# The down projection of a 17-expert gated FFN: three float32r products of rounded halves, or one plain float32 matmul

## The chip, the cores and the metric

The kernel runs on the 8 cores of one Trainium2 chip. Each core takes one of the eight sequences of 1024 tokens with 256 features and works through the whole layer on its own; no core waits for another. The metric is the device time in microseconds (us) of the slowest core. Lower is better.

## The reference

Per sequence the layer is an attention block and a mixture-of-experts FFN, each wrapped in layer norms and a residual. Cut to what matters here:

```python
x = x + _layernorm(_L0_attn_ref(_layernorm(x), W1, b1, W2, b2))     # 16 heads, causal
x = x + _layernorm(_L0_ffn_ref(_layernorm(x), ...))

def _L0_ffn_ref(x, gate_w, expert_bias, w_gate, w_up, w_down, shared_...):
    ...                                                # combine: top 8 of 16 experts
    hg = jnp.einsum('bsd,eid->bsei', x, w_gate)
    hu = jnp.einsum('bsd,eid->bsei', x, w_up)
    h = jax.nn.silu(hg) * hu
    ye = jnp.einsum('bsei,edi->bsed', h, w_down)       # the down projection
    y = jnp.einsum('bsed,bse->bsd', ye, combine)
    g = jnp.einsum('bsd,id->bsi', x, shared_gate_w)
    u = jnp.einsum('bsd,id->bsi', x, shared_up_w)
    return y + jnp.einsum('bsi,di->bsd', jax.nn.silu(g) * u, shared_down_w)
```

All tensors are float32. All 16 experts are computed for every token and weighted by `combine`, so with the shared expert there are 17 experts of 256 x 256 weights: gate, up and down.

## The kernel before

A core holds its tokens as two tiles of 512 (`NT` = 2, `TILE` = 512), a tile as four blocks of 128 (`SUB` = 4), and the 256 features as two chunks of 128 (`KC` = 2). The program has one hand-written instruction stream for each engine: TensorE (PE), VectorE (DVE), ScalarE (ACT), GpSimd (POOL) and SyncE (SP), which only issues DMAs. The streams are tied by semaphores. Two lists set the order on every engine: `ATTENTION` (lines 131 to 227, a planner that puts steps at chosen distances) and `EXPERTS` (lines 230 to 255), which each engine walks in turn, doing its own part of every step.

Almost all matmuls go through `three_products` (L268 to L275). Both operands were split before into a rounded upper half and the rest, both of type float32r, and three matmuls add up hi x hi, hi x lo and lo x hi in PSUM. The profile books all of them on L274.

The expert part runs over `ORDER`, 34 pairs (expert w, token tile t). For pair n:
- PE, `products` (L1187): 2 halves k of the hidden features, gate and up, 2 chunks, 3 products: 24 matmuls of 512 columns.
- ACT and DVE, step "hidden": ACT takes the tanh (L1009), DVE makes `h` from it in two operations (L779, L781), ACT rounds `h` to `hh` (L1013), DVE takes the rest `hl` = `h` - `hh` (L785). Each of these works on 128 x 512 and runs twice for a pair.
- PE, `down` (L1201): 4 blocks of tokens, 2 chunks, 3 products: 24 matmuls of 256 columns, with `hh`, `hl` as the stationary operand (128 x 128) and the halves of the down weights as the moving one. It stands after the `products` of the next pair.
- DVE, `accumulate` (L788): adds the four blocks, weighted, to `y` (L801).

The weights of an expert come by one DMA of 768 KB into one of two stage buffers (`load_expert`, L542). They are split into halves in four places of `k_stack` (`WBUF` = 4), which the attention's keys leave free. For the first four experts DVE does it during the attention (`split`, L755: a cast L760 and a subtraction L762 for each of gate, up and down); for the other 13 POOL does it (`split`, L638: L644 and L648), once the last `down` of the expert four before has been done. SP loads the next expert into a stage buffer when all three parts of the last one in it have been split (L579 and L583). SP's queue also carries the attention's small transfers: the rows of the maxima (L565) and the parts of the inverse sums (`spread_parts`, L545 to L550), and everything on it is issued in order.

The attention's product of probabilities and values (L1174) is the one place where the kernel before multiplies plain float32 operands: for each of 48 blocks of keys 4 matmuls, one per head, each on its own 32 columns of the PE array (`col`, L1173 to L1176). The transposes (L1028) also take plain float32 operands.

## Time and profile before

| | us |
|---|---|
| median of 2 runs | 551.45 |
| the two runs | 550.86, 552.04 |
| span of the profiled execution, slowest core (core 3) | 548.5 |
| spans of the other cores in it | 544.3 to 546.0 |
| PE busy in the span | 496.3 (90%) |
| DVE, ACT, POOL busy | 357.1, 201.7, 176.2 |

The span goes from the first to the last instruction of the core. The profiled execution has no device time of its own beside this span; the median of the two runs lies 2.95 us above it, which is the work of starting and ending around the span. Busy PE time is modelled at its ends: a matmul is shown until its last result is out, while the next one starts earlier, so the step from one start to the next, not the duration shown, is what a matmul costs in a stream. PEld is the load of the stationary operand, shown apart.

### The profile page before, as it was taken

The numbers are of one execution on the slowest core, as the hardware profiler recorded it, in microseconds if no ns is written. First come the engines' busy times: TensorE is split into PE (matmuls) and PEld (weight loads), VectorE is DVE, ScalarE is ACT, GpSimd is POOL, SyncE is SP. The second block draws the span as 40 slices with busy tenths as digits, with TensorE's granted clock in tenths as the row PEclk, the third lists the DMA queues.
The fourth block names the chain that finished last, engine by engine and source line by source line (L and its number), as shares of the span: only waits on it lengthen the run. The fifth ranks groups of instructions, "written<-read, shape, count | busy, mean of one in ns | idle before, by whom it ended". The sixth has DMA issues, their size and how long they took to land.

```text
span 548.5 us, 7805 instructions; the slowest of 8 cores (544.3 to 548.5 us)
## 1 busy us (share of the span) xinstructions
PE 496.3 (90%) x2940; PEld 375.3 (68%) x2940; DVE 357.1 (65%) x715; ACT 201.7 (37%) x365; POOL 176.2 (32%) x199
## 2 busy tenths in 40 slices
PE   0589993999999989999999999999999999999992
PEld 0367652455554744469878888888888888888882
DVE  0656982448997594436758756667666576675666
ACT  2542130755456267842423222222222223222223
POOL 1898000111311141221403883255522455310002
PEclk9989996999999999999999999999999999999996
DMA  7037895300200010300000221111011110000002
GB/s 176 13 77 134 226 123 59 119 3 4 60 4 3 2 43 19 117 3 1 2 0 2 77 97 59 57 59 44 14 59 59 59 59 0 1 2 0 1 0 76
DMA packets 13916, 26.22 MB, mean 48 GB/s; under 512 B 5388, under 2 KB 8088, under 8 KB 13880
## 3 DMA queue, kind: packets, MB, share of 16 engines
q1 hardware_dynamic: 13192, 24.74, 18.2%
q10 hardware_dynamic: 432, 0.92, 0.7%
q0 software_dynamic: 256, 0.08, 0.3%
q8 instruction: 23, 0.38, 0.3%
q14 instruction: 13, 0.11, 0.1%
HBM read 21.23 MB, written 4.19 MB: 46 GB/s over the span
## 4 chain that ended last, share of the span: by engine, by line
PE 79%; DVE 8%; DMA 6%; ACT 2%; issue 2%; SPq 2%; POOL 1%; ACTq 0%; POOLq 0%
PE banks L274 55%; PE banks L1078 12%; PE banks L1174 6%; DMA k_stack<-qk_scratch 4%; PE banks L1080 2%; DMA x<-in_x 2%; DVE max L855 2%; PE banks L1056 1%; SPq L531 1%; PE banks L1028 1%; DVE probs L801 1%; ACT probs L987 1%; ACT normed L317 1%; DVE norm_x_stats L746 0%; SPq L565 0%
## 5 line engine op out<-in xcount | busy, mean ns | idle before, releaser
L274 PE MATMUL banks<-xT_hi,k_stack 128*128 128x512 f32 x544 | 176.6, 396 | 1.0 <-issue 0.8
L855 DVE TENSOR_REDUCE max<-banks 128x1 f32<-128x512 f32 (+3 forms) x160 | 93.8, 627 | 41.9 <-PE banks L1080 30.9
L274 PEld LDWEIGHTS banks<-xT_hi,k_stack 128*128 128x128 f32 x544 | 102.3, 188 | 24.7 <-issue 1.7
L987 ACT ACTIVATE probs<-banks 128x512 f32<-128x512 f32 (+2 forms) x160 | 82.5, 559 | 88.0 <-PE banks L1080 73.0
L274 PE MATMUL banks<-xT_lo,k_stack 128*128 128x512 f32 x272 | 107.5, 395 | 0.0
L274 PEld LDWEIGHTS banks<-k_stack 128*128 128x128 f32 x816 | 101.9, 190 | 4.3 <-DVE k_stack L785 0.9
L274 PE MATMUL banks<-k_stack 128*128 128x256 f32 x816 | 103.2, 283 | 0.7 <-DVE k_stack L785 0.7
L1009 ACT ACTIVATE probs<-banks 128x512 f32<-128x512 f32 x68 | 40.6, 599 | 162.4 <-PE banks L274 162.3
L779 DVE SCALAR_TENSOR_TENSOR probs<-probs,banks 128x512 f32<-128x512 f32 x68 | 46.7, 686 | 82.0 <-ACT probs L1009 81.9
L644 POOL TENSOR_TENSOR k_stack<-w_stage,one 128x512 fp32r<-128x512 f32 x39 | 44.7, 1147 | 114.1 <-PE banks L274 114.1
L1078 PE MATMUL banks<-k_stack,q_stack 128*128 128x512 f32 (+2 forms) x192 | 70.1, 414 | 11.1 <-DMA k_stack<-qk_scratch 9.0
L1078 PE MATMUL banks<-q_stack,k_stack 128*128 128x512 f32 (+2 forms) x192 | 70.9, 419 | 1.7 <-DVE max L855 1.3
L274 PEld LDWEIGHTS banks<-xT_lo,k_stack 128*128 128x128 f32 x272 | 51.2, 188 | 10.9
L1013 ACT ACTIVATE k_stack<-probs 128x512 fp32r<-128x512 f32 x68 | 42.7, 628 | 35.7 <-DVE probs L781 35.7
L801 DVE SCALAR_TENSOR_TENSOR probs<-banks,combine,probs 128x256 f32<-128x256 f32 x128 | 53.0, 476 | 2.4 <-PE banks L274 2.4
L1078 PEld LDWEIGHTS banks<-q_stack,k_stack 128*128 128x128 f32 x192 | 37.1, 198 | 25.5 <-DVE max L855 9.5
L1078 PEld LDWEIGHTS banks<-k_stack,q_stack 128*128 128x128 f32 x192 | 37.5, 199 | 24.0 <-issue 14.2
L648 POOL TENSOR_TENSOR k_stack<-w_stage,k_stack 128x512 fp32r<-128x512 f32 x39 | 50.8, 1302 | 3.0
L785 DVE TENSOR_TENSOR k_stack<-probs,k_stack 128x512 fp32r<-128x512 f32 x68 | 49.0, 722 | 3.0
L781 DVE SCALAR_TENSOR_TENSOR probs<-probs,banks 128x512 f32<-128x512 f32 x68 | 46.7, 687 | 2.3
L1174 PE MATMUL banks<-probs,v 128*32 128x512 f32 (+3 forms) x384 | 41.0, 500 | 2.4 <-ACT probs L987 1.7
L631 POOL DMA_DIRECT2D sums<-attn_raw x8 | 5.9, 741 | 81.7 <-ACT attn_raw L1001 81.7
(118 smaller groups left out, 437.1 us busy)
## 6 DMA issues: line engine op xcount, KB each, us to landing
w_stage<-in_w SPq DMA_DIRECT2D x17, 768.0 KB, 4.2
q_stack<-qk_scratch SPq DMA_DIRECT2D x12, 128.0 KB, 6.8
k_stack<-qk_scratch SPq DMA_DIRECT2D x6, 256.0 KB, 17.2
x<-in_x SPq DMA_DIRECT2D x2, 512.0 KB, 12.0
qk_scratch<-qk_hi SPq DMA_DIRECT2D x4, 256.0 KB, 6.9
qk_scratch<-qk_lo SPq DMA_DIRECT2D x4, 256.0 KB, 7.0
out<-x SPq DMA_DIRECT2D x4, 256.0 KB, 2.2
w_stage<-in_w ACTq DMA_DIRECT2D x1, 768.0 KB, 8.0
```

What stands on the lines that cost most here:

```text
L274: last = pe.matmul(out, a(c), b(c), start=(c == 0 and n == 0), stop=(c == chunks - 1 and n == 2))
L644: pool.tensor_tensor(wh[:, r, a].rearrange("p c n -> p (c n)"), es_[w % STAGES][:, a].rearrange("p c n -> p (c n)"), one[:].broadcast_to(( ...
L648: pool.tensor_tensor(wl[:, r, a], es_[w % STAGES][:, a], wh[:, r, a].bitcast(F32), ALU.subtract).then_inc(s_el, 1)
L779: dve.scalar_tensor_tensor(v[:, k], th[:, k], 1.0, ps_g[:, k], ALU.add, ALU.mult).then_inc(s_g, 1)
L781: dve.scalar_tensor_tensor(h[:, r, k], v[:, k], 0.5, ps_u[:, k], ALU.mult, ALU.mult).then_inc(s_h, 1)
L785: dve.tensor_tensor(hl[:, r, k], h[:, r, k], hh[:, r, k].bitcast(F32), ALU.subtract).then_inc(s_hl, 1)
L801: dve.scalar_tensor_tensor(y[:, t, s], ps_y(t)[:, s], combine[:, t, s, w - 1:w], y[:, t, s], ALU.mult, ALU.add).then_inc(s_acc, 1)
L855: dve.tensor_reduce(m[:, par[0]:par[-1] + 1, pr, i % SUB], heads(step, par, 0, seen(n, i, part)), AX.X, ALU.max).then_inc(s_mx, 1)
L987: act.activation(pt[:, key % PROBS, 2 * pr + par[0]:2 * pr + par[-1] + 1, 0:w], heads(step, par, wide - w, wide), ACT.Exp, scale=float(DH) ...
L1013: act.activation(hh[:, n % 2, k], h[:, n % 2, k], ACT.Copy).then_inc(s_hh, 1)
L1078: last = pe.matmul(o, lhs(par), rhs(par), start=True, stop=mask_at is None)
L1174: last = pe.matmul(po[hd * SLOT:(hd + 1) * SLOT, TILE - w:TILE], vs[:, j, col:col + SLOT], pt[:, key % PROBS, hd, 0:w], start=j == 0, stop ...
```

## The change

`down` multiplies the float32 values themselves. Its stationary operand is `h` as DVE writes it, its moving operand is the down weights as they were loaded, so a pair has 8 matmuls (4 blocks x 2 chunks) in the program in place of 24. `hh` and `hl`, the two ACT and two DVE operations of each pair that made them, and the split of the down weights (4 casts and 4 subtractions on DVE, 26 operations on POOL) are gone. The down weights are moved instead by a DMA from the stage buffer to their place in `k_stack`, 256 KB for each of the 17 experts, issued by SP.

```diff
+        wd = wh[:, :, 2].bitcast(F32)
...
+                def move_down(w):
+                    sp.wait_ge(s_es[w % STAGES], 16 * (w // STAGES + 1))
+                    sp.dma_start(wd[:, w % WBUF], es_[w % STAGES][:, 2]).then_inc(s_wd, 16)
+                def next_expert(w):
+                    sp.wait_ge(s_wd, 16 * (w + 1))
+                    sp.wait_ge(s_el, 2 * (w + 1))
+                    load_expert(w + STAGES)
...
                     if step.kind == "split" and step.args[1] == 2:
                         w, _ = step.args
-                        sp.wait_ge(s_el, 3 * (w + 1))
-                        load_expert(w + STAGES)
+                        freed = max(n for n, (g, _) in enumerate(HALVES) if g * HG <= 3 * w + 2)
+                        sp.wait_ge(s_pv, key_count(freed + 1))
+                        move_down(w)
+                        next_expert(w)
                 spread_parts(NH - 1)
-                for w in range(WBUF + STAGES, NW):
-                    sp.wait_ge(s_el, 3 * (w - STAGES + 1))
-                    load_expert(w)
+                for w in range(WBUF, NW):
+                    sp.wait_ge(s_yp, SUB * (last_use[w - WBUF] + 1))
+                    move_down(w)
+                    if w + STAGES < NW:
+                        next_expert(w)
+                    else:
+                        sp.wait_ge(s_wd, 16 * (w + 1))
...
-                    for a in range(3):
+                    for a in range(2):
...
+                        after(dve, s_yp, SUB * (n - 1))
                         dve.scalar_tensor_tensor(h[:, r, k], v[:, k], 0.5, ps_u[:, k], ALU.mult, ALU.mult
                                                  ).then_inc(s_h, 1)
-                    for k in range(KC):
-                        dve.wait_ge(s_hh, KC * n + k + 1)
-                        dve.tensor_tensor(hl[:, r, k], h[:, r, k], hh[:, r, k].bitcast(F32), ALU.subtract
-                                          ).then_inc(s_hl, 1)
...
-                    if step.kind == "split":
+                    if step.kind == "split" and step.args[1] < 2:
                         split(*step.args)
...
-                        for k in range(KC):
-                            act.wait_ge(s_h, KC * n + k + 1)
-                            after(act, s_yp, SUB * (n - 1))
-                            act.activation(hh[:, n % 2, k], h[:, n % 2, k], ACT.Copy).then_inc(s_hh, 1)
...
-                    pe.wait_ge(s_hl, KC * (n + 1))
+                    pe.wait_ge(s_h, KC * (n + 1))
+                    pe.wait_ge(s_wd, 16 * (w + 1))
...
                     for s in range(SUB):
                         tok = slice(s * P, (s + 1) * P)
-                        three_products(pe, ps_y(t)[:, s], lambda c: hh[:, b, c, tok], lambda c: hl[:, b, c, tok],
-                                              lambda c: wh[:, r, 2, c], lambda c: wl[:, r, 2, c], KC).then_inc(s_yp, 1)
+                        for c in range(KC):
+                            last = pe.matmul(ps_y(t)[:, s], h[:, b, c, tok], wd[:, r, c], start=c == 0, stop=c == KC - 1)
+                        last.then_inc(s_yp, 1)
```

On PE, the last row of the `products` of a pair, the `down` of the pair before, and the first rows of the next `products`, somewhere in the middle of the expert part, before (`xT_hi` and `xT_lo` are the halves of the activations, `k_stack` holds the weights and `hh`, `hl`):

```order
L274 MATMUL banks<-xT_lo,k_stack 128x512
L274 MATMUL banks<-xT_hi,k_stack 128x512
L274 MATMUL banks<-k_stack 128x256 x24
L274 MATMUL banks<-xT_hi,k_stack 128x512
L274 MATMUL banks<-xT_lo,k_stack 128x512
```

and after (`probs` holds `h`):

```order
L274 MATMUL banks<-xT_lo,k_stack 128x512
L274 MATMUL banks<-xT_hi,k_stack 128x512
L1222 MATMUL banks<-k_stack,probs 128x256 x8
L274 MATMUL banks<-xT_hi,k_stack 128x512
L274 MATMUL banks<-xT_lo,k_stack 128x512
```

The block of 24 has become one of 8; the products around it stand as they were.

On SP, the end of the attention, with what each DMA waits for, before (`expert_w_lo` counts the parts that have been split):

```order
L565 DMA q_stack<-neg_max 1x8x128 x3
L543 DMA w_stage<-in_w 128x1536 [waits expert_w_lo]
L550 DMA inverse_by_head<-inverse_parts 4x32x16 [waits spread,inverse_parts]
L550 DMA inverse_by_head<-inverse_parts 4x32x16 x2
L543 DMA w_stage<-in_w 128x1536 [waits expert_w_lo]
L550 DMA inverse_by_head<-inverse_parts 4x32x16 [waits spread,inverse_parts]
L550 DMA inverse_by_head<-inverse_parts 4x32x16 x2
L543 DMA w_stage<-in_w 128x1536 [waits expert_w_lo] x11
```

and after (L547 is `move_down`):

```order
L575 DMA q_stack<-neg_max 1x8x128 x3
L547 DMA k_stack<-w_stage 128x512 [waits expert_w_loaded0,values]
L542 DMA w_stage<-in_w 128x1536 [waits expert_w_lo,w_down_moved]
L560 DMA inverse_by_head<-inverse_parts 4x32x16 [waits spread,inverse_parts]
L560 DMA inverse_by_head<-inverse_parts 4x32x16 x2
L547 DMA k_stack<-w_stage 128x512 [waits expert_w_loaded1,values]
L542 DMA w_stage<-in_w 128x1536 [waits expert_w_lo,w_down_moved]
L560 DMA inverse_by_head<-inverse_parts 4x32x16 [waits spread,inverse_parts]
L560 DMA inverse_by_head<-inverse_parts 4x32x16 x2
L547 DMA k_stack<-w_stage 128x512 [waits expert_w_loaded0,y_products]
L542 DMA w_stage<-in_w 128x1536 [waits expert_w_lo,w_down_moved]
```

Every load of an expert now has the move of a down weight ahead of it, and waits until it has landed; the small transfers of the inverse sums stand behind both.

On DVE, the split of the third and fourth expert at the end of the attention, before (the cast L760 and subtraction L762, L768 is the inverse of the sums, L772 the scaling by it):

```order
L772 TENSOR_TENSOR attn_raw<-attn_raw,banks 128x512
L760 CAST k_stack<-w_stage 128x512
L762 TENSOR_TENSOR k_stack<-w_stage,k_stack 128x512
L760 CAST k_stack<-w_stage 128x512
L762 TENSOR_TENSOR k_stack<-w_stage,k_stack 128x512
L760 CAST k_stack<-w_stage 128x512
L762 TENSOR_TENSOR k_stack<-w_stage,k_stack 128x512
L768 RECIPROCAL inverse<-sums 128x16
```

and after:

```order
L788 TENSOR_TENSOR attn_raw<-attn_raw,banks 128x512
L776 CAST k_stack<-w_stage 128x512
L778 TENSOR_TENSOR k_stack<-w_stage,k_stack 128x512
L776 CAST k_stack<-w_stage 128x512
L778 TENSOR_TENSOR k_stack<-w_stage,k_stack 128x512
L784 RECIPROCAL inverse<-sums 128x16
```

One cast and one subtraction of each expert are gone; nothing else moves there.

## Rows read from the trace of the kernel before

**Rows 1.** The page, the chain that ended last, shares by engine and by line.
```profile
PE 79%; DVE 8%; DMA 6%; ACT 2%; issue 2%; SPq 2%; POOL 1%; ACTq 0%; POOLq 0%
```

**Rows 2.** Two stretches of the expert part: busy us of each engine, granted clock.
```profile
core 3: us, PE busy (x) PEld busy (x) DVE busy (x) ACT busy (x) POOL busy (x), PEclk, DMA share, GB/s
300.00:340.00 40.00, 40.00 (x232) 35.03 (x231) 28.58 (x52) 11.65 (x20) 27.34 (x23) 1.00 0.25 79
460.00:500.00 40.00, 40.00 (x232) 35.03 (x231) 25.81 (x45) 11.73 (x20) 12.52 (x11) 1.00 0.00 1
```

**Rows 3.** Timeline, 400 to 414 us: one down, the products behind it, the next down.
```profile
403.80 3.05 PEld L274 LDWEIGHTS banks<-k_stack 128*128 128x128 f32 x24
404.03 3.03 PE L274 MATMUL banks<-k_stack 128*128 128x256 f32 x24
...
406.89 0.40 PE L274 MATMUL banks<-xT_hi,k_stack 128*128 128x512 f32 x1
...
412.49 1.71 PE L274 MATMUL banks<-k_stack 128*128 128x256 f32 x13
```

**Rows 4.** The page, groups of instructions: the plain float32 products of the attention.
```profile
L1174 PE MATMUL banks<-probs,v 128*32 128x512 f32 (+3 forms) x384 | 41.0, 500 | 2.4 <-ACT probs L987 1.7
```

**Rows 5.** The chain in order of time: these products at 512 and at 256 columns.
```profile
164.19 0.99 PE banks L1174 x8
...
190.98 0.57 PE banks L1174 x8
```

**Rows 6.** Timeline of PE at 191 us: these products at 256 columns, one by one.
```profile
190.50 0.48 PE L1078 MATMUL banks<-k_stack,q_stack 128*128 128x512 f32 x1
190.91 0.42 PE L1174 MATMUL banks<-probs,v 128*32 128x256 f32 x4
...
191.15 0.40 PE L1174 MATMUL banks<-probs,v 128*32 128x256 f32 x4
191.47 0.38 PE L1078 MATMUL banks<-q_stack,k_stack 128*128 128x256 f32 x1
```

**Rows 7.** Timeline at 273 us: eight plain float32 transposes, first of them, next down.
```profile
272.80 0.27 PE L1028 MATMUL banks<-ident,normed 128*128 128x128 f32 x1
...
272.80 1.04 PE L1028 MATMUL banks<-ident,normed 128*128 128x128 f32 x8
...
273.59 3.11 PE L274 MATMUL banks<-k_stack 128*128 128x256 f32 x24
```

**Rows 8.** Timeline, 262 to 284 and 524 to 548 us: starts behind a wait.
```profile
263.88 3.03 PE L274 MATMUL banks<-k_stack 128*128 128x256 f32 x24
...
267.12 0.48 PE L274 MATMUL banks<-xT_hi,k_stack 128*128 128x512 f32 x1 [0.21 <-DVE probs L781]
...
277.68 0.41 PE L274 MATMUL banks<-xT_hi,w_hi 128*16 128x512 f32 x1 [0.98 <-DVE xT_lo L752]
...
530.93 3.02 PE L274 MATMUL banks<-k_stack 128*128 128x256 f32 x24
...
534.61 3.14 PE L274 MATMUL banks<-k_stack 128*128 128x256 f32 x24 [0.66 <-DVE k_stack L785]
```

**Rows 9.** The page, groups that the change removes or cuts; one long subtraction on DVE.
```profile
L1013 ACT ACTIVATE k_stack<-probs 128x512 fp32r<-128x512 f32 x68 | 42.7, 628 | 35.7 <-DVE probs L781 35.7
...
L785 DVE TENSOR_TENSOR k_stack<-probs,k_stack 128x512 fp32r<-128x512 f32 x68 | 49.0, 722 | 3.0
...
137.44 1.66 DVE L762 TENSOR_TENSOR k_stack<-w_stage,k_stack 128x512 fp32r<-128x512 f32 x1
```

**Rows 10.** SP's issues at the end of the attention; times to landing of 256 KB.
```profile
229.46 0.49 SPq L543 DMA_DIRECT2D w_stage<-in_w  x1
241.51 1.75 SPq L550 DMA_DIRECT2D inverse_by_head<-inverse_parts  x3
...
k_stack<-qk_scratch SPq DMA_DIRECT2D x6, 256.0 KB, 17.2
...
out<-x SPq DMA_DIRECT2D x4, 256.0 KB, 2.2
```

More of the change, by code:

```diff
@@ L374, in build @@
         wh, wl = weights[:, :, 0], weights[:, :, 1]
-        hh, hl = (ks[:, H - HG + 2 * part:H - HG + 2 * part + 2].rearrange("p b (c n) -> p b c n", c=KC)
-                  for part in range(2))
+        wd = wh[:, :, 2].bitcast(F32)
         place_stage = stage[0:HG * DH, 1, 0:2 * PLACES * P]
@@ L459, in build @@
         s_eh, s_el = sem("expert_w_hi"), sem("expert_w_lo")
-        s_gu, s_th, s_g, s_h, s_hh, s_hl = (sem(n) for n in (
-            "hidden_products", "tanh", "gated", "hidden", "hidden_hi", "hidden_lo"))
+        s_gu, s_th, s_g, s_h = (sem(n) for n in ("hidden_products", "tanh", "gated", "hidden"))
+        s_wd = sem("w_down_moved")
         s_yp, s_acc, s_ob, s_out = sem("y_products"), sem("accumulated"), sem("out_done"), sem("out_stored")
@@ L646, in split @@
                                            one[:].broadcast_to((P, KC * D)), ALU.mult).then_inc(s_eh, 1)
-                        pool.wait_ge(s_eh, 3 * w + a + 1)
+                        pool.wait_ge(s_eh, 2 * w + a + 1)
                         pool.tensor_tensor(wl[:, r, a], es_[w % STAGES][:, a], wh[:, r, a].bitcast(F32), ALU.subtract
@@ L760, in split @@
                     dve.tensor_copy(wh[:, w, a], es_[w % STAGES][:, a]).then_inc(s_eh, 1)
-                    dve.wait_ge(s_eh, 3 * w + a + 1)
+                    dve.wait_ge(s_eh, 2 * w + a + 1)
                     dve.tensor_tensor(wl[:, w, a], es_[w % STAGES][:, a], wh[:, w, a].bitcast(F32), ALU.subtract
@@ L1191, in products @@
                         banks_free(LAST_USES)
-                    pe.wait_ge(s_el, 3 * (w + 1))
+                    pe.wait_ge(s_el, 2 * (w + 1))
                     pe.wait_ge(s_x1l, KC * (t + 1))
```

## The prediction

> **What bounds the kernel now.** I read the chain of waits first, then the busy time by stretches, then the timeline of the expert part. The chain that ended last is 79% PE [rows 1]. In two stretches of 40 us taken from the expert part PE is busy in all 40.00 of them, at a granted clock of 1.00, that is the 2.4 GHz level, while DVE is busy in 29 and 26, ACT in 12 and POOL in 27 and 13 [rows 2]. So the expert part runs at the pace of PE's own instructions: work taken off DVE, ACT or POOL there returns nothing by itself, and what a down costs on PE enters the end 34 times. The reader should see in the timeline that it is the step between starts that counts: a down starts at 404.03, the next products at 406.89, so 24 matmuls cost 2.86 us, 0.119 each, although each is shown for longer; its weight loads run alongside [rows 3]. The products take from 406.89 to 412.49, 5.60 us, 0.233 a matmul [rows 3], and they don't change.
>
> **The new down, on PE.** Its operation, plain float32 with a full 128 x 128 stationary operand and 256 moving columns, is not in the trace, so I bound it by the two plain float32 operations that are. First, the number: the program issues 48 x 4 = 192 matmuls on probabilities and values, and the trace has 384 [rows 4]: each plain float32 matmul is run as two, each with a weight load of its own. I call one of them a pass. So the 8 matmuls of a down are 16 passes. Second, the length of a pass. Four heads run side by side on 32 array columns each, and a block with its two passes takes 0.99 us at 512 columns and 0.57 at 256 [rows 5]: 0.42 for 256 columns more, 0.21 for each pass. That is twice what 256 columns of float32r cost (0.119). At 256 columns the first pass of the four starts at 190.91, the second at 191.15: 0.24 us [rows 6], of which about 0.02 is the stagger of four starts (the four are shown for 0.42 and 0.40 us, one alone for 0.40 and 0.38 by the same view). The transposes use the full array as the new down does: eight of 128 columns are shown for 1.04 us, one for 0.27, so seven steps take 0.77 and one 0.11 [rows 7]: 0.22 for 256 columns. I take 0.22, from the operation with the full array; 0.21 (the slope alone) and 0.24 are the ends.
> 16 passes x 0.22 = 3.52 us, against 2.86: 0.66 more for a down, x 34 = **+22.4 us**. The ends give 3.36 (+17.0) and 3.84 (+33.3).
>
> Passing between float32r and plain float32 may cost something at both ends of a down. Into the attention's products it took 0.41 where the float32r matmul alone takes 0.23, with a wait for ACT in it, so at most 0.18; out of them 0.32 where a pass takes 0.24, so 0.08 [rows 6]; from the transposes into a float32r down nothing (1.04 - 0.27 = 0.77 for seven steps, and the down's record follows at 273.59) [rows 7]. A gain is excluded, since nothing runs before its operands are there. I take 0.04 for both ends of a down together, near the full-array row: **+1.4 us**, between 0 and 8.8 (34 x 0.26).
>
> On this point the Trainium skill, page "FP8 and Floating Point Precision", section "TensorE Precision Notes", says that true float32 takes four passes through the array (high by high, high by low and so on) where the reduced form takes one. By that rule a down has 8 x 4 passes of 256 columns against 24, and with 256 columns at 0.119 us as in the float32r rows it would be 3.81 us, +32 us in all; the trace agrees with the count of four (two matmuls, each at twice the time per column) and puts the columns a little cheaper, so it stays inside the ends above.
>
> **What the change takes away.** Per pair it removes two ACT operations of 0.63 us and two DVE operations of 0.72 us, 68 of each, 42.7 and 49.0 us in all [rows 9]. The cover of PE hides nearly all of that, and what is late next is PE itself. Where PE does wait for these engines, it gains:
> - At the end the last down can't follow at once: 530.93 + 2.86 = 533.79, but it goes on at 534.61, released by L785 [rows 8]. 0.82 us, gone, since `h` is ready two operations earlier and the down ahead is longer.
> - Early in the expert part the wait at 267.12 is 0.38 (263.88 + 2.86 = 266.74) and the one at 277.68 is 1.23 (273.59 + 2.86 = 276.45) [rows 8]. Both are behind DVE (L781, then L752 behind two L785). DVE loses 1.4 us of work there and PE comes 0.7 later, so I count both as gone: 1.6 us.
> - In the attention DVE and PE take turns. The down's third of the split is four casts and four subtractions, one of the latter 1.66 us long in the middle of the maxima [rows 9]. I count 1.0 us; 0 to 2.1 (that subtraction and the cast ahead of it) are the ends.
> Together **-3.4 us**, between 0 and -4.5.
>
> **The added waits.** SP now waits for the values of a finished half, for the moved weights and for two split parts before it loads the next expert, and the small transfers stand behind that. The move is not in the trace; transfers of 256 KB land in 2.2 us (output rows) to 17.2 us (stacks) [rows 10]. A move has long rows like the output, so I take 2.2. During the attention SP waited before as well, for DVE's third part, which is now gone. The tightest place is the last: the load of 229.46 moves behind one landing, and the next transfer is due at 241.51 [rows 10]; 2.2 fits into those 12 us, 17.2 would put 5 us on the norm of the last half. I take 0, with 0 to 5 us as ends. In the expert part a moved weight is needed three experts, some 50 us, after it is issued, so PE's new wait is over before it is reached; DVE's wait for the down two before is as well, since that down stands ahead of the products DVE works on. POOL's split becomes a third shorter, off the path: 0.
>
> **The sum.** Against the profiled span: 548.5 + 22.4 + 1.4 - 3.4 = 568.9 us. The median of the two runs is 2.95 above the span, and what lies around it doesn't change: **571.9 us**, 3.7% above 551.45. With the ends of the pass, the passing and the gains: 548.5 + 17.0 + 0 - 4.5 + 2.95 = 564.0, and 548.5 + 33.3 + 8.8 - 0 + 2.95 = 593.6.
>
> **Rivals.**
> 1. *The weight load of each next matmul is exposed.* For: behind the second pass of the attention's products the next instruction starts 0.32 us later, not 0.24 [rows 6]. Against: there the next one uses another part of the array, and inside a matmul the second pass's load is hidden; behind the transposes, too [rows 7]. If every matmul paid it, a pair of passes would cost 0.56 (190.91 to 191.47), a down 8 x 0.56 = 4.48, 34 x 1.62 = +55 us: 548.5 + 55 - 3.4 + 2.95 = 603 us. The Trainium skill speaks for this one: page "TensorE: Matmul & The Clock Gate", section "The mechanism", says that weight loads overlap matmuls in flight only when they are on other row groups. By that rule all loads of a down would show already now; the trace disagrees for float32r, where 24 loads run alongside 24 matmuls in 3.05 us [rows 3].
> 2. *Faster: a plain pass runs at the float32r pace.* The place is the same, 16 passes in a down. If a pass of 256 columns with the full array cost 0.119, a down would cost 1.91 and the kernel 34 x 0.95 = 32.3 us less: 548.5 - 32.3 - 3.4 + 2.95 = 516 us. It decides below 2.86 / 16 = 0.179 us a pass. For: only the count of instructions, 16 against 24. Against: both plain float32 operations of the trace take twice the time per column [rows 5, 7].
> 3. *No difference: DVE and ACT set the pace more than PE's busy time shows,* and what they lose pays for the passes. The kernel would need some 20 us back from waits. For: DVE is busy in up to 29 of 40 us [rows 2]. Against: PE shows no idle time there, and the waits I find add up to 3.4 us. It would end near 555.
>
> **How the numbers follow.** The sum above: 76%. Rival 1, whole or in part: 15%. Rival 2: 3%. Rival 3: 3%. A late transfer on SP's queue, or another wait on top: 3%. The likeliest gives 572 us; its own ends are 564 and 594, of which I drop the far one, where three bad ends meet. The range 562 to 594 holds the first case and a part of the first rival. About 2% is what a measurement of this kernel can tell from no change, so slower begins at 562.5: all of the first case, the first rival and the late transfer but for a small part, 93%. Faster by over 2% is rival 2 alone, 3%; within 2% is rival 3 with the low tail, 4%.
>
> **What would show it.** Right: 544 records of plain float32 matmuls in the downs (34 x 16), starts 0.22 us apart, a down of about 3.5 us, PE still without idle time from 285 us on, the last down without a wait, moves landing in a few us, and the products at 5.60. Wrong: steps of 0.12 (rival 2), every other step near 0.32 (rival 1), idle PE behind a moved weight, or an expert part that is not 34 x 0.7 us longer.

## The result and the profile after

The changed kernel takes 565.86 us (median of 2 runs, 565.17 and 566.55) against 551.45: a ratio of 1.0279, with a 95% interval of 1.0196 to 1.0362. The lower end of that interval lies under the 2% that can be told from no change, so this pair of runs alone leaves it open. A later comparison with five runs of the same kernel gave 1.0303, 1.028 to 1.0325 (the last experiment below), and by that it is slower by more than 2%. 571.9 was predicted, 562 to 594 the range; the way and the range hold, the likeliest value is 6 us too long. The span of the slowest core, here core 7, is 563.1 us, against 548.5.

The groups of the page of the changed kernel (busy us, mean ns of one, then idle time ahead), with the products of the attention that [rows 4] showed of before and the moves in the list of DMA issues (KB each, us from issue to landing):

```profile
PE 84%; DMA 5%; DVE 5%; SPq 2%; ACT 2%; issue 1%; POOL 1%; ACTq 0%; POOLq 0%
...
L1222 PE MATMUL banks<-k_stack,probs 128*128 128x256 f32 x544 | 122.7, 379 | 0.0
L1222 PEld LDWEIGHTS banks<-k_stack,probs 128*128 128x128 f32 x544 | 103.1, 190 | 15.4 <-issue 0.2
L1182 PE MATMUL banks<-probs,v 128*32 128x512 f32 (+3 forms) x384 | 41.0, 500 | 2.4 <-ACT probs L999 1.7
k_stack<-w_stage SPq DMA_DIRECT2D x17, 256.0 KB, 2.3
```

The down stands there with 544 matmuls, 34 x 16: each of the 8 that the program issues has run as two passes. No idle time stands before them (0.0), and PE's share of the chain that ended last has gone from 79% [rows 1] to 84%. The 17 moves land in 2.3 us.

The same two stretches as in [rows 2], busy us of each engine, granted clock, share of the DMA engines:

```profile
core 7: us, PE busy (x) PEld busy (x) DVE busy (x) ACT busy (x) POOL busy (x), PEclk, DMA share, GB/s
300.00:340.00 40.00, 40.00 (x179) 33.40 (x178) 20.01 (x36) 5.37 (x9) 15.13 (x13) 1.00 0.29 100
460.00:500.00 40.00, 40.00 (x178) 33.27 (x177) 18.88 (x35) 5.37 (x9) 9.25 (x8) 1.00 0.04 14
```

PE is busy in all of both, as before, and at the same granted clock of 1.00, the 2.4 GHz level. DVE has fallen from 29 and 26 us to 20 and 19, ACT from 12 to 5, POOL from 27 and 13 to 15 and 9. None of that returns time here.

One pair of the steady part, timeline of PE (start, us shown) and the weight loads beside it; it answers to [rows 3]:

```profile
346.76 3.44 PEld L1222 LDWEIGHTS banks<-k_stack,probs 128*128 128x128 f32 x16
347.00 3.62 PE L1222 MATMUL banks<-k_stack,probs 128*128 128x256 f32 x16
350.26 0.58 PE L274 MATMUL banks<-xT_hi,k_stack 128*128 128x512 f32 x1
350.68 0.39 PE L274 MATMUL banks<-xT_lo,k_stack 128*128 128x512 f32 x1
...
356.04 1.24 PE L1222 MATMUL banks<-k_stack,probs 128*128 128x256 f32 x5
```

A pair goes from 347.00 to 356.04, 9.04 us, where before it took 412.49 - 404.03 = 8.46: 0.58 more. The first product shows how a start can mislead: it is booked at 350.26 and shown for 0.58, where the others of its kind have 0.40. The next product gives the step that counts: 350.68 - 347.00 = 3.68 is the 16 passes and one product, and with a product at 0.233 [rows 3] the passes take 3.45, that is 0.216 each. By that the first product would start at 350.45, 0.19 later than it is booked. The 16 loads run inside that time.

The early expert part, the downs in the timeline of PE, where before there were waits of 0.38 and 1.23 behind two downs [rows 8]:

```profile
262.78 3.62 PE L1222 MATMUL banks<-k_stack,probs 128*128 128x256 f32 x16
...
272.69 3.62 PE L1222 MATMUL banks<-k_stack,probs 128*128 128x256 f32 x16
```

Neither these nor the matmuls behind them show idle time of PE now.

The end. First DVE before, beside the last two of [rows 8] (the last subtractions L785, the accumulations L801, and L295 and L301, the statistics of the norm that follows), then the changed kernel, where L813 is the accumulation and L798 makes `h`:

```profile
533.08 1.47 DVE L785 TENSOR_TENSOR k_stack<-probs,k_stack 128x512 fp32r<-128x512 f32 x2
534.48 1.65 DVE L801 SCALAR_TENSOR_TENSOR probs<-banks,combine,probs 128x256 f32<-128x256 f32 x4
536.05 1.39 DVE L295 BATCH_NORM_STATS2 norm_y_stats<-probs 128x6 f32<-128x256 f32 x4
537.48 0.38 DVE L301 BATCH_NORM_AGGREGATE norm_y_meanvar<-norm_y_stats 128x2 f32<-128x6 f32 x4
537.77 1.63 DVE L801 SCALAR_TENSOR_TENSOR probs<-banks,combine,probs 128x256 f32<-128x256 f32 x4
```

```profile
546.02 7.07 PE L1222 MATMUL banks<-k_stack,probs 128*128 128x256 f32 x32
547.57 0.69 DVE L798 SCALAR_TENSOR_TENSOR probs<-probs,banks 128x512 f32<-128x512 f32 x1
548.18 0.87 DVE L813 SCALAR_TENSOR_TENSOR probs<-banks,combine,probs 128x256 f32<-128x256 f32 x2
549.67 0.87 DVE L813 SCALAR_TENSOR_TENSOR probs<-banks,combine,probs 128x256 f32<-128x256 f32 x2 [0.63 <-PE banks L1222]
552.19 1.81 DVE L813 SCALAR_TENSOR_TENSOR probs<-banks,combine,probs 128x256 f32<-128x256 f32 x4
```

The last two downs are one block of 32 passes: the 0.82 us of wait between them is gone. But the end did not hang on that wait. Before, DVE worked from the subtractions to the last accumulation without a pause, each row starting within 0.1 us of where the one ahead ends, and that accumulation ended at 539.40, 1.65 after PE (534.61 + 3.14 = 537.75): DVE's own queue set the end. Now DVE waits for PE (0.63 at 549.67), and ends at 554.00, 0.91 after it (546.02 + 7.07 = 553.09).

**Where the time went.** When the expert part begins differs by up to 5 us between the cores of one run (231.6 to 236.3 us after the span's start, in the changed kernel), so I compare the medians of the eight cores, piece by piece, worked out from the starts of the downs in the traces. The piece of 28 pairs is the same on all eight cores of a run to 0.01 us.

| us, median of 8 cores | before | after | difference |
|---|---|---|---|
| start of the span to the first products of the expert part | 234.60 | 234.20 | -0.40 |
| from there to the first down | 11.78 | 11.78 | 0 |
| first to fifth down (4 pairs) | 44.32 | 44.68 | +0.36 |
| fifth to last but one (28 pairs) | 236.89 | 253.31 | +16.42 |
| last but one down to the end | 17.58 | 17.07 | -0.51 |
| span | 545.17 | 561.02 | +15.85 |

The steady piece gives the price of a pair: 236.89 / 28 = 8.460, 253.31 / 28 = 9.047, that is +0.586. Over 34 pairs it is +19.9. What the other pieces fall short of it are the gains: 0.36 - 4 x 0.586 = -2.0 in the first four pairs, -0.51 - 2 x 0.586 = -1.7 at the end, and -0.4 in the attention. 19.9 - 2.0 - 1.7 - 0.4 = 15.8.

### The profile page after: what moved, and what is told of

The parts are those of the page before. It is cut to its first block, busy times and chain, and to the rows that moved or that the text cites. A ratio compares the mean times of both kernels' runs of the same rounds, so it can differ in the third digit from the quotient of the medians.

```text
span 563.1 us, 7138 instructions; the slowest of 8 cores (558.4 to 563.1 us)
## 1 busy us (share of the span) xinstructions
PE 514.6 (91%) x2668; PEld 380.3 (68%) x2668; DVE 309.0 (55%) x639; ACT 162.1 (29%) x297; POOL 140.2 (25%) x173
## 4 chain that ended last, share of the span: by engine, by line
PE 84%; DMA 5%; DVE 5%; SPq 2%; ACT 2%; issue 1%; POOL 1%; ACTq 0%; POOLq 0%
PE banks L274 39%; PE banks L1222 21%; PE banks L1086 12%; PE banks L1182 6%; DMA k_stack<-qk_scratch 4%; PE banks L1088 2%; DMA x<-in_x 2%; DVE max L867 2%; PE banks L1064 1%; SPq L530 1%; PE banks L1036 1%; ACT probs L999 1%; SPq L575 0%; PE banks L1106 0%; DVE xT_lo L703 0%
## 5 line engine op out<-in xcount | busy, mean ns | idle before, releaser
L274 PE MATMUL banks<-xT_hi,k_stack 128*128 128x512 f32 x544 | 182.1, 406 | 0.8 <-issue 0.8
L1222 PE MATMUL banks<-k_stack,probs 128*128 128x256 f32 x544 | 122.7, 379 | 0.0
L1222 PEld LDWEIGHTS banks<-k_stack,probs 128*128 128x128 f32 x544 | 103.1, 190 | 15.4 <-issue 0.2
L813 DVE SCALAR_TENSOR_TENSOR probs<-banks,combine,probs 128x256 f32<-128x256 f32 x128 | 55.7, 477 | 21.1 <-PE banks L1222 21.0
L660 POOL TENSOR_TENSOR k_stack<-w_stage,one 128x512 fp32r<-128x512 f32 x26 | 27.0, 1040 | 160.2 <-PE banks L1222 160.2
L1086 PEld LDWEIGHTS banks<-k_stack,q_stack 128*128 128x128 f32 x192 | 37.5, 200 | 23.8 <-issue 14.2
L798 DVE SCALAR_TENSOR_TENSOR probs<-probs,banks 128x512 f32<-128x512 f32 x68 | 46.7, 687 | 2.4
L664 POOL TENSOR_TENSOR k_stack<-w_stage,k_stack 128x512 fp32r<-128x512 f32 x26 | 33.6, 1292 | 2.0
L1088 PE MATMUL banks<-mask,ident_bf 128*128 128x128 bf16 x128 | 30.0, 234 | 0.0
L1088 PE MATMUL banks<-maskT,ident_bf 128*128 128x128 bf16 x128 | 29.6, 231 | 0.0
```

The source lines that it names most:

```text
L274: last = pe.matmul(out, a(c), b(c), start=(c == 0 and n == 0), stop=(c == chunks - 1 and n == 2))
L664: pool.tensor_tensor(wl[:, r, a], es_[w % STAGES][:, a], wh[:, r, a].bitcast(F32), ALU.subtract).then_inc(s_el, 1)
L798: dve.scalar_tensor_tensor(h[:, r, k], v[:, k], 0.5, ps_u[:, k], ALU.mult, ALU.mult).then_inc(s_h, 1)
L813: dve.scalar_tensor_tensor(y[:, t, s], ps_y(t)[:, s], combine[:, t, s, w - 1:w], y[:, t, s], ALU.mult, ALU.add).then_inc(s_acc, 1)
L1086: last = pe.matmul(o, lhs(par), rhs(par), start=True, stop=mask_at is None)
L1088: last = pe.matmul(o[:, mask_at:mask_at + P], identb[:], m[:], start=False, stop=True)
```

## The experiments

In each the pieces are worked out as above (medians of eight cores). The ratios are to the kernel before, run beside it on the same chip; there it took 548.5 to 549.8 us (medians), against 551.45 above, so ratios and pieces can be compared between the experiments, and times only to some 3 us. All of them are edits of the changed kernel, unless it is said.

### The halves made again

The theory: PE's own passes set the time, and the work taken off ACT and DVE is worth something only where PE waited. Here ACT and DVE make `hh` and `hl` as before, and nothing reads them.

```diff
+                    for k in range(KC):
+                        dve.wait_ge(s_hh, KC * n + k + 1)
+                        dve.tensor_tensor(hl[:, r, k], h[:, r, k], hh[:, r, k].bitcast(F32), ALU.subtract
+                                          ).then_inc(s_hl, 1)
...
+                        for k in range(KC):
+                            act.wait_ge(s_h, KC * n + k + 1)
+                            after(act, s_hl, KC * (n - 1))
+                            act.activation(hh[:, n % 2, k], h[:, n % 2, k], ACT.Copy).then_inc(s_hh, 1)
```

> The changed kernel with the two ACT and two DVE operations of each pair back (the halves of h are made again, 68 + 68 operations), but nobody reads them. Theory (PE sets the pace; the freed work was covered): the 28 pairs from the fifth down to the last but one stay at 253.3 us; only the end grows by about 0.8, since the subtraction stands again ahead of the accumulation on DVE, and the first four pairs by up to 1; all in all 1 to 2 us above the changed kernel, 566 to 568. Rival (the removed operations paid for part of the passes all along): 0.1 to 0.3 us for every pair, 569 to 576.

Measured: 566.39 us, ratio 1.0324 (1.0302 to 1.0347). The 28 pairs take 253.30 (253.31), the first four 45.59 (44.68), the end 17.56 (17.07). Its two stretches and its end:

```profile
300.00:340.00 40.00, 40.00 (x178) 33.35 (x178) 24.73 (x44) 10.88 (x19) 16.29 (x15) 1.00 0.29 99
460.00:500.00 40.00, 40.00 (x178) 33.27 (x177) 24.40 (x45) 9.97 (x17) 9.24 (x8) 1.00 0.04 14
```

```profile
546.66 7.07 PE L1234 MATMUL banks<-k_stack,probs 128*128 128x256 f32 x32
548.81 1.47 DVE L805 TENSOR_TENSOR k_stack<-probs,k_stack 128x512 fp32r<-128x512 f32 x2
550.20 1.65 DVE L821 SCALAR_TENSOR_TENSOR probs<-banks,combine,probs 128x256 f32<-128x256 f32 x4
553.50 1.63 DVE L821 SCALAR_TENSOR_TENSOR probs<-banks,combine,probs 128x256 f32<-128x256 f32 x4
```

The halves are 91.7 us of work on ACT and DVE over the 34 pairs [rows 9], and in the 28 steady pairs they are worth nothing. They are worth 0.91 in the first four pairs and 0.49 at the end, where DVE ends 553.50 + 1.63 - (546.66 + 7.07) = 1.40 behind PE in place of 0.91. With the subtractions back, DVE's queue sets the end again, at 17.56 as before the change (17.58), though PE's last two downs are 2 x 0.586 = 1.17 longer. The rest of the gains, 2.0 + 1.7 - 1.4 = 2.3, comes without the removal of any of this work: 1.1 in the first pairs, where the longer downs fill time in which PE waited before, and 1.2 at the end, where their price is hidden behind DVE.

### The halves made and waited for

As above, and PE waits for `hl` ahead of a down, as before.

```diff
-                    pe.wait_ge(s_h, KC * (n + 1))
+                    pe.wait_ge(s_hl, KC * (n + 1))
```

> As the last, and the down waits for both halves as before the change. Theory: the steady 28 pairs stay at 253.3 us, since the halves are ready long before the down; the wait ahead of the last down and those of the first four pairs come back in part (0 to 1.5 us in all, less than the 2.4 us of before, because PE reaches them later): 566 to 569. Rival (the halves set the pace): a step over 9.05 us for every pair, 570 and more.

Measured: 566.42 us, ratio 1.0313 (1.0282 to 1.0343); all pieces of the expert part as in the last experiment to 0.01 us. The wait before the last down comes back in part:

```profile
547.70 7.40 PE L1234 MATMUL banks<-k_stack,probs 128*128 128x256 f32 x32
551.37 3.32 PEld L1234 LDWEIGHTS banks<-k_stack,probs 128*128 128x128 f32 x16 [0.47 <-DVE k_stack L805]
```

The last two downs take 7.40 in place of 7.07, and the second starts 551.37 - 547.70 = 3.67 after the first in place of 3.45, released by the subtraction. It costs nothing, since DVE's queue sets the end. Waiting for `h` in place of `hl` was no part of the gain by itself.

### The third part of the split back

POOL and DVE split the down weights again, into the place of the unread lower half, and SP loads an expert after three parts.

```diff
-                    sp.wait_ge(s_el, 2 * (w + 1))
+                    sp.wait_ge(s_el, 3 * (w + 1))
...
-                    for a in range(2):
+                    for a in range(3):
+                        hi = wh if a < 2 else wl
...
-                    if step.kind == "split" and step.args[1] < 2:
+                    if step.kind == "split":
```

> The changed kernel with the split of the down weights back (4 casts and 4 subtractions on DVE, 26 operations on POOL, into a place nobody reads), and SP waits for all three parts again. Theory: the expert part is unchanged (first four pairs 44.7, 28 pairs 253.3, end 17.1); the attention loses what it gained, 0.4 to 1.0 us: 566 to 567. Rival (the split was what the attention waited for): 2 us or more.

Measured: 566.57 us, ratio 1.0321 (1.0293 to 1.0349). POOL works half as much again in the first stretch (24.61 us in 40, against 15.13), PE stays at 40.00, and every piece of the expert part is that of the changed kernel to 0.01 us. So the split is free there. In the attention it is not. From the first scores to the expert part the cores of one run differ too much to tell (194.9 to 196.7 us in the changed kernel). But counted from the 25th of the matmuls that the profile shows as `banks<-q_stack,k_stack`, some 137 us ahead of the expert part and ahead of every split, they agree to 0.1 us. From there the medians of the five kernels that split three parts (before, this one, and the three below that are edits of the kernel before) are 137.78 or 137.79 us, and of the seven that split two 137.19 to 137.22. So the third part of the split costs 0.57 us, with the moves and waits of the changed kernel or without them. 0.37 of it appears some 98 us ahead of the expert part, just behind the long subtraction of [rows 9] (137.44 of 237.93 us, where the expert part begins), the rest some 33 us ahead.

### Half of a down

Only the first of the two chunks of hidden features is multiplied; the other half of every down is left out.

```diff
-                        for c in range(KC):
-                            last = pe.matmul(ps_y(t)[:, s], h[:, b, c, tok], wd[:, r, c], start=c == 0, stop=c == KC - 1)
+                        for c in range(1):
+                            last = pe.matmul(ps_y(t)[:, s], h[:, b, c, tok], wd[:, r, c], start=True, stop=True)
```

> The changed kernel with the first of the two chunks of hidden features alone in the down: it leaves out half of the sum, 8 passes in place of 16 for each pair. Theory (PE sets the pace, a pass costs 0.216): 34 x 8 x 0.216 = 58.8 us less, 507 us, a step of 7.33 us. Rival (another engine or a wait is close behind PE): a step over 7.4, 510 us and more.

Measured: 510.89 us, ratio 0.9295 (0.927 to 0.9319). PE's timeline:

```profile
405.19 1.89 PE L1222 MATMUL banks<-k_stack,probs 128*128 128x256 f32 x8
...
412.51 1.24 PE L1222 MATMUL banks<-k_stack,probs 128*128 128x256 f32 x5
```

A pair takes 7.32, as worked out: 9.047 - 7.320 = 1.727 for 8 passes, 0.216 each. Twice that, 3.454, is all that the new down costs by the other way (2.86 + 0.586 = 3.446), so nothing is left for passing between float32r and plain float32. The total missed by 4 us: the first four pairs take 40.62 and not 44.68 - 4 x 1.727 = 37.77, the end 16.18 and not 17.07 - 2 x 1.727 = 13.62. With shorter downs the waits for DVE are back at both ends: in the first pairs PE stands still for 1.4 and 0.7 us behind DVE's L798, which makes `h`, and L768, which makes `xT_lo`, and at the end DVE's last accumulation ends 2.8 us after PE, so that DVE's queue sets the end, at 16.18 without the halves. This is the other side of the 2.3 us above.

### Operands swapped

The weights become the stationary operand and `h` the moving one, 512 columns wide: 8 passes of 512 columns in place of 16 of 256. The sums come out with features and tokens exchanged.

```diff
-                    for s in range(SUB):
-                        tok = slice(s * P, (s + 1) * P)
+                    for o in range(KC):
+                        feat = slice(o * P, (o + 1) * P)
                         for c in range(KC):
-                            last = pe.matmul(ps_y(t)[:, s], h[:, b, c, tok], wd[:, r, c], start=c == 0, stop=c == KC - 1)
-                        last.then_inc(s_yp, 1)
+                            last = pe.matmul(ps[:, 4 + 2 * t + o], wd[:, r, c, feat], h[:, b, c], start=c == 0, stop=c == KC - 1)
+                        last.then_inc(s_yp, 2)
```

> The changed kernel with the operands of the down exchanged: the weights stand still and h moves, so a pair has 4 matmuls of 512 columns in the program, 8 passes; the result stands with features and tokens exchanged, so what is accumulated from it is another number, of the same size and at the same times. Theory (the price goes by columns, two cycles for each column and pass, and some 3 ns for a pass): 8 x 0.43 = 3.44 us, the same time within 0.5 us, 565 to 566. Rival (a fixed price for each pass, such as a weight load that isn't hidden, is a part of the 0.216): 8 passes cost clearly less than 3.45 us; with 0.05 us fixed it would be 0.4 us a pair, 552 us.

Measured: 564.05 us, ratio 1.0264 (1.0237 to 1.0292). PE's timeline:

```profile
346.99 3.60 PE L1222 MATMUL banks<-probs,k_stack 128*128 128x512 f32 x8
350.02 0.80 PE L274 MATMUL banks<-xT_hi,k_stack 128*128 128x512 f32 x1
350.66 0.39 PE L274 MATMUL banks<-xT_lo,k_stack 128*128 128x512 f32 x1
```

350.66 - 346.99 - 0.233 = 3.44, 0.43 a pass, and a pair takes 9.027, 0.02 less than with twice as many passes and loads. The price goes by columns; 8 passes fewer with their loads save 0.02 / 8 = 0.0025 us each. A weight load that shows (the first rival) would have been halved here.

### The move twice

SP moves every down weight a second time, into the place of the unread lower half, and everything that waited for one move waits for two.

```diff
+                    sp.dma_start(wl[:, w % WBUF, 2].bitcast(F32), es_[w % STAGES][:, 2]).then_inc(s_wd, 16)
...
-                    sp.wait_ge(s_wd, 16 * (w + 1))
+                    sp.wait_ge(s_wd, 32 * (w + 1))
...
-                    pe.wait_ge(s_wd, 16 * (w + 1))
+                    pe.wait_ge(s_wd, 32 * (w + 1))
```

> The changed kernel with every move of a down weight issued twice, the second to a place nobody reads, and all waits for both. Theory (the moves are off the path): 0 to 0.5 us, 565.5 to 566.5; each issue of SP a little later. Rival (the moves or SP's waits cost part of the 14.4 us): 2 us or more, seen as PE idle behind a moved weight or later small transfers in the attention.

Measured: 564.54 us, ratio 1.0286 (1.0262 to 1.0309). The pieces of the expert part are the same to 0.04 us, with the DMA engines at 0.35 in the first stretch in place of 0.29. SP at the end of the attention, in the changed kernel (start, us of the issue):

```profile
218.98 0.55 SPq L547 DMA_DIRECT2D k_stack<-w_stage  x1
222.22 0.33 SPq L542 DMA_DIRECT2D w_stage<-in_w  x1
225.79 1.84 SPq L560 DMA_DIRECT2D inverse_by_head<-inverse_parts  x3
227.74 0.52 SPq L547 DMA_DIRECT2D k_stack<-w_stage  x1
230.10 0.33 SPq L542 DMA_DIRECT2D w_stage<-in_w  x1
239.84 1.76 SPq L560 DMA_DIRECT2D inverse_by_head<-inverse_parts  x3
```

The load of an expert follows its move by 3.24 and 2.36 us, and the last small transfers are issued at 239.84, almost 10 us after the load ahead of them. With the second move the attention takes what it took, 137.21 us from the 25th matmul named above. The moves lie off the path, with room for a second one.

### Two products

An edit of the kernel before: of the three float32r products of a down the one with the rest of `h` is left out, so a down has 16 float32r matmuls, as many as the plain one has passes. ACT and DVE still make the halves.

```diff
-                        three_products(pe, ps_y(t)[:, s], lambda c: hh[:, b, c, tok], lambda c: hl[:, b, c, tok],
-                                              lambda c: wh[:, r, 2, c], lambda c: wl[:, r, 2, c], KC).then_inc(s_yp, 1)
+                        two_products(pe, ps_y(t)[:, s], lambda c: hh[:, b, c, tok],
+                                     lambda c: wh[:, r, 2, c], lambda c: wl[:, r, 2, c], KC).then_inc(s_yp, 1)
```

> The kernel before with the third product of the down left out (the rest of h times the upper half of the weights), the halves of h made and waited for as before: 16 float32r matmuls of 256 columns, as many records as the plain float32 down has. Theory (a plain pass costs twice a float32r matmul of the same columns): 8 x 0.119 = 0.95 us less for a pair than before, 34 x 0.95 = 32 us, less 1 to 2 us for waits at both ends that come out longer: 519 to 522. Rival (16 instructions cost what 16 instructions cost): near 566, or at least over 540.

Measured: 522.66 us, ratio 0.9499 (0.9467 to 0.953). The down and the product behind it:

```profile
405.65 2.07 PE L283 MATMUL banks<-k_stack 128*128 128x256 f32 x16
407.56 0.40 PE L274 MATMUL banks<-xT_hi,k_stack 128*128 128x512 f32 x1
```

407.56 - 405.65 = 1.91, 0.119 a matmul. For the same 16 loads, the same 16 x 256 columns and the same place, the plain passes take 3.45. This is the second rival's world, and the changed kernel does not live in it.

### The value rounded once

As the last one, and DVE writes `h` straight in the rounded type, so ACT's copy and DVE's subtraction go too. The rest of `h` is left out of the result.

```diff
-                        dve.scalar_tensor_tensor(h[:, r, k], v[:, k], 0.5, ps_u[:, k], ALU.mult, ALU.mult
+                        after(dve, s_yp, SUB * (n - 1))
+                        dve.scalar_tensor_tensor(hh[:, r, k], v[:, k], 0.5, ps_u[:, k], ALU.mult, ALU.mult
...
-                    pe.wait_ge(s_hl, KC * (n + 1))
+                    pe.wait_ge(s_h, KC * (n + 1))
```

> As the last, and DVE writes h rounded to float32r itself, so that the ACT copy and the DVE subtraction are gone; the rest of h is left out of the down altogether. Theory: PE sets the pace, so the steady step is that of the two products, 7.51 us, and the ends gain what the changed kernel gained there, 2 to 4 us: 516 to 519. Rival (with a shorter down DVE or ACT set the pace in the two products): 5 us or more below the two products.

Measured: 517.87 us, ratio 0.9427 (0.9405 to 0.9449). Against the last one the first four pairs lose 2.0 us (42.99 to 41.01), the end 1.4 (17.58 to 16.18), and a pair 0.025 (7.525 to 7.500). With downs this short the halves are worth 28 x 0.025 + 3.4 = 4.1 us, where beside the plain downs they were worth 1.4: the shorter PE's own work here, the more a late engine shows. The page shows it as idle time ahead of the downs, first with the halves, then without:

```profile
L283 PE MATMUL banks<-k_stack 128*128 128x256 f32 x544 | 70.7, 282 | 1.7 <-DVE k_stack L794 1.6
```

```profile
L283 PE MATMUL banks<-k_stack 128*128 128x256 f32 x544 | 70.6, 282 | 0.3 <-DVE k_stack L791 0.2
```

### One product

As the last one, with the rest of the down weights left out as well: 8 float32r matmuls to a down.

```diff
-                        two_products(pe, ps_y(t)[:, s], lambda c: hh[:, b, c, tok],
-                                     lambda c: wh[:, r, 2, c], lambda c: wl[:, r, 2, c], KC).then_inc(s_yp, 1)
+                        for c in range(KC):
+                            last = pe.matmul(ps_y(t)[:, s], hh[:, b, c, tok], wh[:, r, 2, c], start=c == 0, stop=c == KC - 1)
+                        last.then_inc(s_yp, 1)
```

> The kernel with h rounded once, and with one float32r product in the down: the rests of h and of the down weights are both left out of the sum (the rest of the weights is still made, unread). 8 matmuls of 256 columns for a pair. Theory (PE sets the pace, 0.117 to 0.119 a matmul): steady step 7.50 - 8 x 0.118 = 6.56 us, 34 x 0.94 = 32 us less, of which the first four pairs and the end keep 2 to 4 for waits as in the half of the down: 488 to 491 us. Rival (at a step of 6.56 the chain tanh, two DVE operations, down comes late): a step over 6.7, 495 and more.

Measured: 491.16 us, ratio 0.8946 (0.8928 to 0.8965). A pair takes 6.546, 0.954 less than with two products, 0.119 a matmul: the pace of PE holds down to here. This kernel and the last two are faster than both the kernel before and the changed one, and they pay for it with the rounding that they leave uncorrected.

### The changed kernel again

No edit; five runs, to settle the ratio.

> The changed kernel once more without any edit, in five rounds, to narrow the interval of its ratio (1.020 to 1.036 before). Theory (34 x 0.586 us on PE less about 4 us at both ends, with 0 to 1 in the attention): 15 to 16 us, a ratio of 1.027 to 1.030. Rival (the passes cost less in the median execution than in the profiled one): under 1.025.

Measured: 565.36 us, ratio 1.0303 (1.028 to 1.0325).

## Why the prediction held, and which terms were off

**What bounds the kernel: held in the steady part.** Taking the halves off ACT and DVE moved the 28 pairs by 0.01 us in 253; taking 8 passes off PE moved each pair by their full length. It did not hold at the end of the kernel, as the gains below show.

**The pass and the passing: right in kind, both a little too dear.** A down has 16 passes, as worked out. A pass takes 0.216 where 0.22 was taken from the transposes: 34 x (3.52 - 3.446) = 2.5 us too much. Passing between the types costs nothing where 0.04 a down was taken: 1.4 too much. The full-array row of the transposes [rows 7] had shown no cost at the one end, and the value was drawn away from it by the 0.08 behind the attention's products [rows 6]. There the next matmul also goes from a quarter of the array to the whole of it; a down does not, and it shows no such cost. Whether that step is what costs the 0.08, no run here shows. Together the price of a pair came out at 0.586, not 0.70, over 34 pairs 19.9 and not 23.8. This is the step that was mis-sized most.

**The gains: 4.1 by the table, taken as 3.4, the one at the end for a wrong reason.** The prediction priced the last two downs in full and took back the wait of 0.82 between them. Neither was right. With the halves made, the end takes 17.56 to 17.58 us whatever a down costs on PE (2.86 before, 3.45 in the first two experiments, 1.91 with two products); without them it takes 16.18 or 16.19 with every short down (half of a down, the value rounded once, one product). So DVE's queue set the end before the change, and the wait of PE cost nothing. With the halves gone and the plain downs PE sets it, at 17.07: 0.51 gained, and the price of 2 x 0.586 = 1.17 not paid, 1.7 in all. That the 0.82 lay on the right side of it is luck. The first pairs gave 2.0 for 1.6 taken, and there the reason was half right: the halves are worth 0.9 of it, the longer downs that cover waits 1.1. The gain in the attention was taken as 1.0 and is 0.57, from the split alone; the table has 0.40, since the stretch ahead of the splits, where the cores differ, happened to take longer.

**The rest of the 6 us.** The span was forecast as 568.9 and is 563.1. 3.9 of the 5.8 are the pass and the passing, 0.7 the gains. The other 1.2 lie in the core that was profiled: the slowest core stood 548.5 - 545.17 = 3.3 above the median of the eight in the kernel before, and 563.1 - 561.02 = 2.1 above it after.

**The moves and the added waits: held**, at no cost that shows, and a second move of the same size costs nothing either.

**The rivals.** The exposed load fell: 16 passes with 16 loads take 3.45, and half as many loads for the same columns save 0.02. The Trainium skill, page "TensorE: Matmul & The Clock Gate", section "The mechanism", says in one place that loads overlap matmuls in flight only on other row groups, and in another that a load for a background weight buffer is pulled ahead too; the prediction took the first alone. The trace disagrees with the first for plain float32 as it did for float32r, since 16 loads of 0.19 us stand beside 16 passes of 0.216 on the whole array with no idle time of PE, and fits the second, though it does not show the buffer. The faster pace fell by the two products (1.91 against 3.45 for the same columns). That DVE and ACT set the pace fell for the steady part by the halves made and unread; for the end it was true of DVE.

## What to carry to other kernels

Count passes times columns on the engine that bounds the stage, and price a new operation by rows that use the engine in the same way, here the whole array; fewer instructions in the program say little. Work taken off the other engines came back only where the bound engine did not set the pace, at the first pairs, at the end, and with 0.57 us in the attention. At the end of a stage ask which engine works to its last instruction without a pause: a wait of the other one may cost nothing, as the 0.82 here, and longer work of it may cost nothing either, as the last two downs here. The same waits are hidden by longer work and come back with shorter work, so a price per step is exact in the steady part and off by a few us at the ends.

## What the runs showed of the hardware

Plain float32 is not four thirds of three float32r products, as a count of passes at one pace would have it (4 against 3), but 1.21: a plain pass of 256 columns takes 0.2155 us (3.446 / 16), so a whole plain product takes 0.431, while three float32r matmuls of 256 columns take 3 x 0.119 = 0.357. From the passes of 512 columns (3.426 / 8 = 0.428) a plain pass streams 256 columns in 0.213 and has 0.0025 beside it, 0.83 ns a column, two cycles of 2.4 GHz. The float32r matmuls take 0.119 and 0.233 for 256 and 512 columns, 0.446 ns a column, which is more than one cycle (0.417). All of this is from the steady part, at a granted clock of 1.00. The Trainium skill, page "FP8 and Floating Point Precision", section "TensorE Precision Notes", counts four passes for true float32; the trace agrees, with two matmuls at two cycles a column each.
